# Decay mask of a state-space mixer: two products into one accumulation, or one product with step rows and a mask on B C

### Which function is being tuned?

```python
def step(h, inp):                       # one token; 8 heads of 64, state of 128
    dti, xi, Bi, Ci = inp
    dA = jnp.exp(dti * A)               # A < 0: decays are at most 1
    h = h * dA[:, :, None, None] + dti[:, :, None, None] * xi[..., None] * Bi[:, None, None, :]
    y = jnp.einsum('bhpn,bn->bhp', h, Ci)
    return (h, y)
```

### What does the change do?

The 36 rows of the product become 128: 92 step rows are added. Row n of `later` is 1 from token n on, and its partner in `ends_i` is -2^100 for columns before n; the sum is far below zero above the diagonal wherever a step row lies between, and 92 of the 127 places have one (`STEPS_AT`). The first two matmuls and the tiles `far` and `after` of the mixer fall away. The product B C goes to another bank (`Q(b, 3)`), and VectorE, no longer ScalarE, brings it to SBUF, times the mask `upto`, once per half-step (`keep_earlier`). The decays, which can now be over 1 in the places that B C's mask sets to zero, are limited to 1 in the instruction that multiplies them.

```diff
@@ -48,6 +48,7 @@
 PARS = 4
 PIECES = 4
 EROWS = PIECES * (H + 1)
+STEPS_AT = [n for n in range(1, P) if n % 3 != 2 or n > 3 * (EROWS - 1)]
 FAR = -2.0 ** 100
 SERIES = [1.0 / (2 * n + 1) for n in range(8, -1, -1)]
 EW = KD * 2 * INTER + D
@@ -152,13 +153,12 @@
         raw = [sb(f"raw_w{n}", [P, cols]) for n, cols in enumerate((IN_COLS, IN_COLS, KI * D, KD * 2 * D))]
         rms = sb("rms", [P, KI])
         dcol = sb("dcol", [P, KI])
-        upto = sb("upto", [P, P])
-        after_raw = sb("after_raw", [P, P])
-        far_raw = sb("far_raw", [P, P])
+        after = sb("after", [P, P])
+        later = sb("later", [P, P])
         dtb = sb("dtb", [P, H])
         negA = sb("negA", [P, H])
         w_dt = sb("w_dt", [P, KD, 2 * ROWS_DT - H])
-        head = sb("head", [EROWS, H, P])
+        head = sb("head", [P, H, P])
         x = [sb(f"px{n}", [P, MT, D]) for n in range(XBUF)]
         st = two("pst", [P, MT, 6])
         mv = two("pmv", [P, MT, 2])
@@ -222,7 +222,7 @@
         pieces.append((t["glu_w"], wglu[0][:, :, :].rearrange("p a b -> p (a b)"),
                        wglu[1][:, :, :].rearrange("p a b -> p (a b)")))
         OUT_PIECE = KD
-        consts = [(w_dt[:, :, ROWS_DT - H:ROWS_DT], "W_dt"), (rms, "rms_w"), (upto, "upto"), (after_raw, "after"), (far_raw, "far"), (convw, "conv_w"),
+        consts = [(w_dt[:, :, ROWS_DT - H:ROWS_DT], "W_dt"), (rms, "rms_w"), (upto, "upto"), (after, "after"), (later, "later"), (convw, "conv_w"),
                   (convb, "conv_b"), (dtb, "dt_bias"), (negA, "A_log"), (dcol, "D_col"), (glub, "glu_b")] + route_consts
         CONSTS = 16 * len(consts)
 
@@ -461,12 +461,11 @@
                     modulate(n)
                     if n == 2:
                         act.wait_ge(c_in, CONSTS)
-                        for src, dst in ((after_raw, after), (far_raw, far)):
-                            act.activation(dst[:, :], src[:, :], ACT.Copy)
                     if n == 3:
                         act.wait_ge(head_in, 16)
                         for c in range(CH):
-                            act.activation(ends_j[c][PIECES * H:EROWS, :], ones[PIECES * H:EROWS, :], ACT.Copy)
+                            for rows_of in (slice(PIECES * H, 2 * PIECES * H), slice(2 * PIECES * H, P)):
+                                act.activation(ends_j[c][rows_of, :], later[rows_of, :], ACT.Copy)
                             last = act.activation(ends_i[c][:, :, :], head[:, :, :], ACT.Copy)
                         last.then_inc(heads_set, 1)
                     if 4 <= n < 4 + len(pieces):
@@ -729,6 +727,7 @@
         btg_ps = sems("btg_ps", 1)
         xdt_done = sems("xdt_done", CH)
         btok_done = sems("btok_done", 1)
+        kept_g = sems("kept_g", 1)
         dec_ps = sems("dec_ps", CH)
         dec_done = sems("dec_done", CH)
         w_done = sems("w_done", CH)
@@ -760,15 +759,15 @@
         ln2 = sems("ln2", 3)
         early_counts, counts = counts, []
         kept_semaphores = len(taken)
-        ends_j = [sb(f"ends_j{c}", [EROWS, P], F32R) for c in range(CH)]
+        ends_j = [sb(f"ends_j{c}", [P, P], F32R) for c in range(CH)]
         par = both("par", [P, PARS, CH, H])
         hT = [[sb(f"hT_{b}{p}", [P, KD, GROUP]) for p in range(2)] for b in range(NB)]
-        ends_i = [sb(f"ends_i{c}", [EROWS, H, P], F32R) for c in range(CH)]
+        ends_i = [sb(f"ends_i{c}", [P, H, P], F32R) for c in range(CH)]
         state = both("state", [P, DI])
         xc = both("xc", [P, MC, TAPS - 1 + GROUP])
         best = kept("best", [P, MT, 8])
 
-        prepare_tokens(nc, sem, t, mod, gate_b_row, gate_ln, ident, minus_half, bank, win, wout, wglu, after, far,
+        prepare_tokens(nc, sem, t, mod, gate_b_row, gate_ln, ident, minus_half, bank, win, wout, wglu, upto,
                        convw, convb, skip_w, glub,
                        [(ones, "ones"), (earlier, "earlier"), (gatew, "gate_w"), (gateb, "gate_b"), (slot0, "slot0"),
                         (tail_of, "tail_of")], early_counts, ends_i, state, xc, best, run,
@@ -1230,7 +1229,7 @@
                         pe.transpose(Q(b, 2)[:, tok], cv[b][:, KI, tok], ident[:, :])
                     for c in range(CH):
                         tok = slice(c * P, (c + 1) * P)
-                        last = pe.matmul(Q(b, 2)[:, GROUP + c * P:GROUP + (c + 1) * P], cv[b][:, KI, tok],
+                        last = pe.matmul(Q(b, 3)[:, tok], cv[b][:, KI, tok],
                                          cv[b][:, KI + 1, tok], start=True, stop=True)
                     last.then_inc(btg_ps[b], 1)
 
@@ -1246,16 +1245,11 @@
                             pe.wait_ge(pos_read, i - 1)
                     else:
                         pe.wait_ge(dec_done[b], CH * i + c)
-
-                    for half_heads in range(2):
-                        pe.matmul(Q(b, 2 + half_heads)[:, :].rearrange("p (h i) -> p h i", h=4), far[:, :],
-                                  after[:, :].unsqueeze(1).to_broadcast([P, 4, P]), start=True, stop=False,
-                                  skip_group_check=True)
                     for half_heads in range(2):
                         heads = slice(half_heads * 4, half_heads * 4 + 4)
                         last = pe.matmul(Q(b, 2 + half_heads)[:, :], ends_j[c][:, :],
                                          ends_i[c][:, heads, :].rearrange("p h i -> p (h i)"),
-                                         start=False, stop=True, skip_group_check=True)
+                                         start=True, stop=True)
                     last.then_inc(dec_ps[b], 1)
 
                 def within(b, i, c):
@@ -1284,7 +1278,7 @@
                 def state_add(b, i, c):
                     pe.wait_ge(xend_done[b], CH * i + c + 1)
                     pe.wait_ge(btok_done[b], i + 1)
-                    pe.wait_ge(dec_done[b], CH * i + CH)
+                    pe.wait_ge(kept_g[b], i + 1)
                     pe.matmul(Q(b, 3)[:, :], bg[b][:, 0, c, :], xend[b][:, c, :],
                               start=True, stop=True).then_inc(add_ps[b], 1)
 
@@ -1441,8 +1435,7 @@
                 def copy_b(b, i):
                     act.wait_ge(btg_ps[b], i + 1)
                     act.wait_ge(add_ps[b], CH * i)
-                    act.wait_ge(w_done[b], CH * i)
-                    act.activation(bg[b][:, :, :, :].rearrange("p m c n -> p (m c n)"), Q(b, 2)[:, :],
+                    act.activation(bg[b][:, 0, :, :].rearrange("p c n -> p (c n)"), Q(b, 2)[:, 0:GROUP],
                                    ACT.Copy).then_inc(btok_done[b], 1)
 
                 def decays(b, i, c):
@@ -1602,10 +1595,18 @@
 
                 def times_decay(b, i, c):
                     dve.wait_ge(dec_done[b], CH * i + c + 1)
-                    dve.wait_ge(btok_done[b], i + 1)
-                    dve.tensor_tensor(dec[b][:, c, :, :], dec[b][:, c, :, :],
-                                      bg[b][:, 1, c, :].unsqueeze(1).to_broadcast([P, H, P]),
-                                      ALU.mult).then_inc(w_done[b], 1)
+                    dve.wait_ge(kept_g[b], i + 1)
+                    dve.scalar_tensor_tensor(dec[b][:, c, :, :], dec[b][:, c, :, :], 1.0,
+                                             bg[b][:, 1, c, :].unsqueeze(1).to_broadcast([P, H, P]),
+                                             ALU.min, ALU.mult).then_inc(w_done[b], 1)
+
+                def keep_earlier(b, i):
+
+                    dve.wait_ge(btg_ps[b], i + 1)
+                    dve.wait_ge(w_done[b], CH * i)
+                    dve.tensor_tensor(bg[b][:, 1, :, :], Q(b, 3)[:, 0:GROUP].rearrange("p (c n) -> p c n", c=CH),
+                                      upto[:, :].unsqueeze(1).to_broadcast([P, CH, P]),
+                                      ALU.mult).then_inc(kept_g[b], 1)
 
                 def scale_from_state(b, i, c):
                     dve.wait_ge(yst_ps[b], CH * i + c + 1)
@@ -1719,6 +1720,8 @@
                         assign(dve, *placed)
                     if tail:
                         gated(*tail)
+                    if second:
+                        keep_earlier(*second)
                     if tail:
                         norm2(*tail)
                     if second:
@@ -2376,6 +2379,7 @@
         return np.concatenate([slices(w13.T).reshape(P, KD * 2 * INTER), w2.T], axis=1)
 
     r = np.arange(P)
+    steps = np.array(STEPS_AT)[:, None]
     out = {
         "x": a["x"].reshape(NB, STEPS, CH, P, D).transpose(0, 1, 3, 2, 4),
         "c_col": a["c"].T.reshape(KD, P, NB).transpose(1, 0, 2),
@@ -2399,9 +2403,12 @@
         "upto": (r[:, None] <= r[None, :]).astype(np.float32),
         "after": (r[:, None] > r[None, :]).astype(np.float32),
         "ones": np.ones((P, P), np.float32),
-        "far": np.eye(P, dtype=np.float32) * np.float32(FAR),
-        "minus_head": np.broadcast_to(-(np.arange(EROWS)[:, None] // PIECES == np.arange(H)[None, :]
```

(14 more changed lines are left out.)

### Where does the old version spend its time?

The page is one execution under the profiler, slowest core; times in us unless marked ns, Lnnn a source line. Parts: engine busy times, 40 slices in busy tenths (PEclk is TensorE's granted clock), DMA queues, the critical chain, the costliest instruction groups (busy, mean ns, idle before and its releaser), DMA issues. The chain is left out here.

```text
span 1934.6 us, 35851 instructions
## 1 busy us (share of the span) xinstructions
PE 1609.3 (83%) x10690; PEld 1343.0 (69%) x10690; DVE 1323.2 (68%) x3304; ACT 1107.9 (57%) x2311; POOL 982.6 (51%) x940
## 2 busy tenths in 40 slices
PE   6749999999999999999999886258888787786798
PEld 4337777777777777777777775147778777776565
DVE  6647788888888888888888776524444444443588
ACT  4535767676767676676767565435555545554222
POOL 2103345565565656565655556735555555555443
PEclk9869999999999999999999998579999999999899
DMA  8620111121121222121221113755555455552998
GB/s 280 213 73 22 38 35 57 60 73 66 65 74 59 69 70 70 61 79 58 71 69 62 66 49 109 233 153 157 153 160 168 148 166 158 157 155 87 355 400 321
DMA packets 149272, 237.88 MB, mean 123 GB/s; under 512 B 27788, under 2 KB 96140, under 8 KB 148912
## 3 DMA queue, kind: packets, MB, share of 16 engines
q1 hardware_dynamic: 123200, 165.83, 27.3%
q0 software_dynamic: 25344, 69.50, 9.7%
q10 hardware_dynamic: 544, 0.26, 0.0%
HBM read 128.28 MB, written 109.35 MB: 123 GB/s over the span
## 5 line engine op out<-in xcount | busy, mean ns | idle before, releaser
L2141 POOL DMA_INDIRECT ys_dram<-byo,bids x272 | 260.9, 959 | 256.4 <-DVE bids L2121 156.7
L1580 DVE SCALAR_TENSOR_TENSOR cv<-xc,convw,cv 128x256 f32<-128x256 f32 x576 | 300.1, 588 | 14.2 <-ACT cv L1421 13.9
L1055 POOL DMA_INDIRECT xs_dram<-rows,dest x256 | 267.5, 1045 | 77.6 <-issue 74.4
L115 PE MATMUL bank<-wh,bhh 128*128 x544 | 161.5, 297 | 78.1 <-ACT bhh L2046 67.5
L2094 DVE TENSOR_TENSOR bhl<-bank,bhh 128x512 fp32r<-128x512 f32 x136 | 94.1, 692 | 192.5 <-ACT bhh L2046 181.5
L2046 ACT ACTIVATE bhh<-bank 128x512 fp32r<-128x512 f32 x136 | 83.5, 614 | 182.2 <-PE bank L1979 173.0
L115 PEld LDWEIGHTS bank<-wh,bhh 128*128 128x128 f32 x544 | 103.5, 190 | 91.4 <-issue 91.3
L116 PE MATMUL bank<-wl,bhh 128*128 x544 | 154.4, 284 | 1.4 <-issue 1.4
L117 PE MATMUL bank<-wh,bhl 128*128 x544 | 154.2, 284 | 0.8 <-issue 0.8
L115 PE MATMUL bank<-hTh,win_hi 128*128 128x256 f32 x384 | 115.4, 301 | 16.7 <-POOL hTl L1823 10.5
L1270 PE MATMUL bank<-xdt,dec 128*128 128x64 f32 x1024 | 122.6, 273 | 5.7 <-DVE dec L1606 5.7
(11 more groups left out here) (272 smaller groups left out, 5268.9 us busy)
## 6 DMA issues: line engine op xcount, KB each, us to landing
bx<-xs_dram SPq DMA_DIRECT2D x272, 129.0 KB
cy<-ys_dram SPq DMA_DIRECT2D x32, 1024.0 KB, 12.8
px<-in_x SPq DMA_DIRECT2D x16, 512.0 KB, 5.4
h_t<-phT SPq DMA_DIRECT2D x16, 512.0 KB, 3.6
hT<-h_t SPq DMA_DIRECT2D x32, 256.0 KB
xr<-in_x SPq DMA_DIRECT2D x32, 256.0 KB
x_dram<-xr SPq DMA_DIRECT2D x32, 256.0 KB, 2.0
h_dram<-h SPq DMA_DIRECT2D x32, 256.0 KB
```

The costliest lines, as they stand in the source:

```text
L115: pe.matmul(out, a_hi, b_hi, start=start, stop=False, skip_group_check=True)
L1055: pool.indirect_dma_start(out=xs_dram[:, :], out_offset=bass.IndirectOffsetOnAxis(ap=dest[p][:, CH * b + c, k:k + 1], axis=0), in_=rows[b] ...
L1580: dve.scalar_tensor_tensor(cv[b][:, m, :], xc[b][:, m, tap:tap + GROUP], convw[:, m, tap:tap + 1], cv[b][:, m, :], ALU.mult, ALU.add).then ...
L2141: pool.indirect_dma_start(out=ys_dram[:, :], out_offset=bass.IndirectOffsetOnAxis(ap=ids[u % XBUF][:, n:n + 1], axis=0), in_=yo[u % YBUF][ ...
```

### How fast was the old version?

| | |
|---|---|
| time, median of 3 runs | 1944.52 us (1940.91 to 1946.15) |
| span of the profiled execution | 1934.6 us |
| mean granted TensorE clock | 0.954 of full speed |
| busy, whole span: TensorE, VectorE, ScalarE, GpSimd | 83%, 68%, 57%, 51% |
| busy from 600 to 800 us (mixer), of 200 us | TensorE 184.16, VectorE 169.29, ScalarE 138.82, GpSimd 118.85 us; clock 1.00 |
| `far` and `after` matmuls, 400 to 1100 us | 84, busy 27.2 us, mean 405 ns |
| product of the ends, 400 to 1100 us | 84, busy 30.7 us, mean 445 ns |
| VectorE before its gating, idle for ScalarE's tanh, whole span | 7.3 us in 4 cases |

### What was expected?

The prediction took VectorE's stretch from the addition after the output projection to the gated sum, not TensorE, to bound the mixer's half-steps. It summed 1944.5 - 5 (early half-steps) + 1 (head load) to about 1940 us, range 1926 to 1949.

### Faster or slower?

New time over old: 0.9963, so close to no change.

| kernel | median, us | executions | ratio to the kernel before (95% interval) |
|---|---|---|---|
| before | 1944.52 (1937.72 to 1951.00) | 17 | |
| after | 1937.29 (1933.08 to 1943.71) | 17 | 0.9963 (0.9948 to 0.9978) |

On this chip the change makes the kernel 7.2 us faster, 0.37%. The two profiled executions stand the other way round: spans of 1934.6 us before and 1937.2 us after. The profiled execution of before was shorter than every timed one of its kernel, so these two traces show how the work of a half-step moved, but not where the 7.2 us came from.

What follows compares the result with a forecast made beforehand.

Steps and rivals of the forecast that it cites:

- VectorE's stretch from the addition behind the output projection to the gated sum sets the half-step: Mixer's steady stretch: VectorE works without a pause there, 622.45 to 633.75 us; TensorE, 92% busy, does not set the length.
- 0.27 us: Start of VectorE's stretch in the mixer: claimed to begin only 0.27 us after TensorE delivered.
- The time taken out becomes waiting: Mixer, TensorE ahead of the gated sum's transposes: at most 1.26 us per half-step taken out becomes more waiting there.
- the 1.26 us estimated as freed: TensorE in each half-step: four matmuls fall away, 0.63 us a pair; 40 us over 32 half-steps if TensorE set the pace.
- VectorE's new masking fits into a pause: Between gated sum and normalisation: one masking of 128x256 from PSUM, 0.42 us, fits where VectorE idles 0.75 us.
- The feared 0.42 us per half-step: Strongest way to slower: masking not hidden, VectorE's path longer in 32 half-steps, 1958 us with head load; slower had chance 0.12.
- The minimum costs nothing: In the mixer's decay product: the minimum rides on that instruction and should cost nothing.
- Four early half-steps without the choice of experts give 5 us: Start of the mixer, where VectorE waited for ScalarE's tanh: each can keep about 1.2 us, 5 us in sum.
- The larger load of the head costs 1 us: Head load, larger after the change: takes perhaps 1 us back.
- a change of at most 0.3%: Whole kernel: time within 0.3% of before, chance 0.52; faster by over 0.3% had 0.36.

### Why was the prediction right in its number, and wrong in where the gain lies?

The main cause of the small change is that TensorE's freed time became waiting. Four matmuls are gone from each half-step, and in 21 half-steps TensorE is idle for 27.6 us more, 1.31 us in each; over 32 half-steps this would be some 42 us, yet the kernel took 1937.29 instead of 1944.52 us, 7.2 less. On another chip, where the new kernel took 1922.84 us, it took 1921.87 with its product of the ends issued twice, so with as many matmul passes as before.

- *VectorE's stretch from the addition behind the output projection to the gated sum sets the half-step.* Right for the short half-steps, those without the choice of experts: the gated sum stands 10.6 us behind the addition in both kernels, and 0.24 us more in that stretch made the half-step 0.24 us longer (32.34 instead of 32.10). In the long ones 0.24 us more cost nothing that can be seen. The prediction misread one row: 0.27 us is not how long after TensorE's delivery VectorE began, but how long it had waited for it (it began 0.04 us after, 622.41 to 622.45). So the output projection belongs to the path that sets the half-step; the four matmuls stand behind it.
- *The time taken out becomes waiting.* Right, but elsewhere than said. It was to be ahead of the transposes of the gated sum; that wait is 18.5 us in sum before and 18.7 after. It went to two earlier places where TensorE waits for ScalarE: for its normalised rows (6.5 to 20.3 us) and ahead of B's transposes for its exponentials (0 to 17.5 us). These two grew by 1.49 us per half-step, more than the 1.26 us estimated as freed; all idle time grew by 1.31.
- *VectorE's new masking fits into a pause.* Right: it takes 0.42 us, the idle time falls from 0.75 to 0.41 us, and the normalisation starts where it did. The feared 0.42 us per half-step did not come. Added up for 32 half-steps and with the head's 1 us it would have made 1959 us; the prediction has 1958.
- *The minimum costs nothing.* Right in the steady stretch: the median of the decay product, which the minimum rides on, is 1.22 us before and after. In some of the first half-steps it took 2.1 us, as it met GpSimd's instruction on the state.
- *Four early half-steps without the choice of experts give 5 us.* This step failed. The first four took 125.86 us before and 125.60 after, 0.3 us less; in three more traces of the new kernel 124.81, 126.42 and 127.21. Only three of the four cases of the wait lie at the start, the fourth is at the mixer's end (1202 us). There VectorE waits for ScalarE's tanh, and it was taken that the tanh would come earlier. It doesn't: TensorE, rid of two matmuls, waits for ScalarE's normalised rows instead (0.34 us before, 1.00 after), so that the projection whose tanh it is starts at the same time. VectorE's wait for that tanh is 2.11 us before and 2.12 after.
- *The larger load of the head costs 1 us.* Not to be seen: over three pairs of traces the mixer began 1.0 us later, 1.1 us earlier and 0.1 us earlier.

So 1940 us lay near the measured 1937.29 us, but by luck: not by the gain that was counted. The outcome, 0.37% faster, is also not the one held likeliest, a change of at most 0.3%, but the next, with a chance of 0.36. What moves the time are two effects that the prediction did not have. One gives: short half-steps in which TensorE's results come late get rarer. On one chip, whose before and after differ by 6.5 us, five of eleven such half-steps lasted 33.07 us or more before, one after, where 32.1 is usual, and these eleven account for 5.6 us. The other takes: with more waiting, TensorE's clock is granted at half (1.2 of 2.4 GHz) behind the transposes of the gated sum in three to five of ten long half-steps (those with the choice of experts), which then last 0.75 to 0.9 us longer; before, in none of thirty. Which is larger differed from chip to chip. The ratio was 0.9963 and 0.9961 in two sets, 0.9995 in a third, and 1.0028 on a chip where the one trace of before shows no late short half-step, so that nothing could be gained there. The first measurement's own two traces stand the other way round from its times, so that its 7.2 us come from rarer late results is argued from the other set with the same ratio, and not shown in it.

That the waits let the clock fall there is shown by a kernel that takes them away and keeps the rest of the change: with the product of the ends issued five times per chunk instead of twice the two new waits were 0.30 to 0.44 us and at most 0.15 in the long half-steps, and behind the transposes none of ten ran at half clock, where the new kernel had three on the same chip. What this would give back is not shown, as that kernel is 24.7 us slower: the results come late more often, and TensorE waits 13.8 instead of 4.7 us for the decays. The Trainium skill's page "TensorE: Matmul & The Clock Gate" describes under "HAM oscillation — how this bites in real kernels" that a TensorE which waits for its operands between bursts can be put back to the half clock each time. The traces agree, with 1.80 instead of 1.02 us for the product from the state, but where the page's example has one long wait for a DMA, here it followed three of 1.00, 0.85 and 1.43 us.

Why results come late, by some 1.4 us when VectorE reads the product from the state, stays open. What is late is TensorE's signal: it came 3.02 instead of 1.61 us after the recorded end of the product, and the signal of the next pair of matmuls, recorded 0.86 us behind, followed within 0.05 us. That looks like signals held up and let go together, rather than work that runs behind, but no run tests it. TensorE's load has to do with it: on one chip nine, five and one of eleven short half-steps were 32.7 us or longer with five, four and two passes per chunk. But the number of passes leaves the recorded start of the transposes as it is. The Trainium skill's page "Perfetto Trace Analysis", under "Tensor Engine Instruction (MATMUL, LD_WEIGHTS)", says that the end of a TensorE record is worked out from the instruction's size and not observed. The traces agree: with five passes the transposes of the gated sum have the same records, 0.75 us behind it and 0.66 us long, and their result reached VectorE 1.38 instead of 0.70 us after they began.

### What carries over to other kernels?

Where one engine's stretch sets the step, time taken from another is margin, but not without end: with two passes per chunk given back to TensorE the time stayed on one chip, with three it rose by 25 us on another. Before counting a gain from a removed instruction, follow the engine to its next wait, and to the next but one; in the early half-steps the gain counted as 5 us ended in the very next wait, for ScalarE. And when a change lengthens TensorE's waits, look at the clock in the stretch behind them, and try the kernel on more than one chip before believing a third of a per cent.

### What did the runs show of the hardware?

- The same two kernels stood at 0.9961 on one chip and at 1.0028 on another, each beyond its interval; the kernel before itself took 1918.6, 1939.7 and 1944.6 us on three chips.
- A VectorE instruction with both inputs in SBUF takes longer beside GpSimd's work on SBUF. The masking of `val` took 0.58 us while GpSimd added, and 0.21 us when it came behind that. A decay product of 1.22 us took 2.11 us when it started 0.01 us after GpSimd's 1.04 us on the state. The Trainium skill's page "SBUF — State Buffer", under "Who interferes with whom", has this as an exclusive lock: a VectorE instruction with two SBUF inputs contends with a GpSimd one that reads SBUF, as the second input comes through the shared read interface. The traces agree: 2.11 us is near 1.04 and 1.22 in sum (2.26).
- Four matmuls of 512 columns took 1.23 us to the next matmul where two contract 128 rows and two add 36 rows to the result (630.40 to 631.07 for the latter two alone, 0.67 us), and 0.93 us where all four contract 128 rows and none adds (630.53 to 631.46). Two that contract 128 rows and don't add took 0.46 us (636.44 to 636.90), so that the change freed 0.77 us per chunk, more than the recorded 0.63 us of the two that fell away. Whether the 0.30 us between 1.23 and 0.93 are due to the rows or to the adding is not shown.
